# Attention layers with written-out items and moved work slots, and a last stage with more sequences in flight

### What is the reference?

```python
def layer(xc, p):
    qs = (xc @ wq.T).reshape(B, S, H, 2, F)
    ks_ = (xc @ wk.T).reshape(B, S, H, 2, F)
    scores = jnp.einsum('bqhif,bkhif->ibhqk', qs, ks_) * F ** (-0.5)
    atts = jax.nn.softmax(scores, axis=-1)
    att = atts[0] - dw * atts[1]
    vs = (xc @ wv.T).reshape(B, S, H, D // H)
    o = jnp.einsum('bhqk,bkhe->bqhe', att, vs)
    o = o / jnp.sqrt(jnp.mean(o * o, axis=(-2, -1), keepdims=True) + RMS_EPS) * rw
    xa = (o.reshape(B, S, D) @ wo.T + bob) * (1.0 - dw)
    xc = xa + xc
    h = _layernorm(xc, g1, bn1)
    h = jax.nn.gelu(h @ w1.T + bb1, approximate=False)
    xc = h @ w2.T + bb2 + xc
    return (xc, None)
...
h = h + _L1_attn_ref(_layernorm(h, axis=-1), ...)
h = h + _L1_ffn_ref(_layernorm(h, axis=-1), L1_ffn_weight, L1_ffn_bias)
```

### What does the change do?

- Attention layers: the loop over pairs of items is gone, all 64 items are written out, and waits are on constants. The PSUM bank of a tile is its running number modulo 3.
- The four parts of the second MLP product (`down`) go from slots 1, 3, 5, 7 to 5, 8, 10, 13, and wait for the copy of the values. The value projection goes from slot 13 (for the next item) to slot 61 (for the item after it), and ScalarE's copy of it stands right behind the first exponential of the next item. The slots between move by two to five, and the operations on VectorE and ScalarE with them.
- Last stage: the loop is written out, buffers are 4 or 8 deep instead of 1 or 2, the steps of a sequence are spread over eight turns, and the two scalings of the norms go from VectorE to ScalarE, with scale and shift made on GpSimd.

```diff
+DOWN_SLOTS = (5, 8, 10, 13)
 UP_SLOTS = (44, 48, 51, 54)
...
-        def walk(eng, item):
-
-            for i in range(2):
-                item(i, i)
-            with eng.Fori(1, ITEMS // 2 - 1) as pair:
-                for par in range(2):
-                    item(pair * 2 + par, par, inner=True)
-            for i in range(ITEMS - 2, ITEMS):
-                item(i, i % 2)
-
...
-                if maxima:
-                    load_value_weights(it + 1)
                 if projections:
+                    load_value_weights(it + 2)
                     load_projection_inputs(it + 2)
...
-                pe.wait_ge(exp_done, count(t - 1 if par == 0 and n < 2 else t - 2))
+                pe.wait_ge(exp_done, count(t - 2))
...
-                if n in (1, 3, 5, 7) and tail_end:
-                    down(it - 2, wt[par], n // 2, oq_taken, 4 * it - 1)
-                if n == 10 and tail:
-                    turn_quad(it - 1, 3, x2_done if tail_end else oq_taken, it - 1 if tail_end else 4 * it - 1)
-                if n == 13 and maxima:
-                    values(it + 1, oq_taken if tail else k_out, 4 * it if tail else 2)
-                if n == 16 and projections:
-                    turn_x(it + 2)
-                if n == 19 and tail:
-                    turn_o(it - 1, xt_done if projections else v_done if maxima else oq_taken,
-                           it + 3 if projections else it + 2 if maxima else 4 * it)
-                if n == 22 and projections:
+                if n in DOWN_SLOTS and tail_end:
+                    down(it - 2, wt[par], DOWN_SLOTS.index(n), v_done if maxima else oq_taken, it + 2 if maxima else 4 * it - 1)
+                if n == 15 and tail:
+                    turn_quad(it - 1, 3, x2_done if tail_end else v_done, it - 1 if tail_end else it + 2)
+                if n == 18 and projections:
+                    turn_x(it + 2, oq_taken if tail else v_done, 4 * it if tail else 2)
+                if n == 22 and tail:
+                    turn_o(it - 1, xt_done if projections else oq_taken, it + 3 if projections else 4 * it)
+                if n == 25 and projections:
                     project(it + 2, 0, ot_done if tail else xt_done, it if tail else it + 3)
-                if n == 25 and tail:
+                if n == 28 and tail:
                     project_o(it - 1, w, q_out if projections else ot_done, it + 3 if projections else it)
-                if n == 28 and projections:
+                if n == 31 and projections:
                     project(it + 2, 1, x1_done if tail else q_out, it if tail else it + 3)
-                if n == 31:
+                if n == 34:
                     turn_quad(it, 0, k_out if projections else x1_done, it + 3 if projections else it)
...
-                if n == 58:
+                if n == 57:
                     turn_quad(it, 2, u_in_done if tail else oq_taken, HT * it if tail else it * 4 + 2)
                 if n == 3 and tail:
                     weigh_values(it - 1, 1 - par, STEPS - 1)
-
-            def item(it, par, inner=False):
-                tail, tail_end, maxima, projections = runs(it, inner)
+                if n == 61 and projections:
+                    values(it + 2, oq_taken, it * 4 + 3)
...
+                    exps(it, m)
+                    if m == 0 and maxima and tail:
+                        keep_values(it + 1, 1 - par)
                     if m == 4 and tail:
                         copy_quad(it - 1, 3)
-                    if m == issued(13) - 1 and maxima:
-                        keep_values(it + 1, 1 - par)
-                    if m == issued(16) - 1 and projections:
+                    if m == issued(18) - 1 and projections:
                         copy_x(it + 2)
-                    if m == issued(19) - 1 and tail:
+                    if m == issued(22) - 1 and tail:
                         scale_o(it - 1, w)
-                    if m == issued(22) - 1 and projections:
+                    if m == issued(26) - 1 and projections:
                         keep_projection(it + 2, 0)
-                    if m == issued(28) - 1 and projections:
+                    if m == issued(32) - 1 and projections:
                         keep_projection(it + 2, 1)
                     if m in (20, 36, 52):
                         copy_quad(it, m // 16 - 1)
                     if m == issued(41) - 1 and tail:
                         affine_h(it - 1, w)
                     for j, n in enumerate(UP_SLOTS):
-                        if m == issued(n) - 1 and tail:
+                        if m == min(issued(n + 1), TILES) - 1 and tail:
                             hidden(it - 1, w, j)
                 if tail:
                     gelus(it - 1)
...
-                    if n == 0:
+                        maximum(it + 1, n)
+                    if n == 1:
                         turn_maxima(it, 1)
-                    if n == 8 and tail_end:
+                    if n == DOWN_SLOTS[-1] + 1 and tail_end:
                         add_mlp(it - 2)
-                    if n == 11 and tail:
+                    if n == 15 and tail:
                         normalise(it - 1, 3)
-                    if n == 21 and tail:
+                    if n == 24 and tail:
                         sum_squares(it - 1)
-                    if n == 26 and tail:
+                    if n == 29 and tail:
                         add_attention(it - 1, (0, 1))
-                    if n == 27 and tail:
+                    if n == 30 and tail:
                         add_attention(it - 1, (2, 3))
-                    if n == 28 and tail:
+                    if n == 31 and tail:
                         statistics(it - 1)
-                    if n == 29 and tail:
+                    if n == 32 and tail:
                         moments(it - 1)
-                    if n == 32:
-                        normalise(it, 0)
                     if n == 33 and maxima:
                         turn_maxima(it + 1, 0)
-                    if n == 39:
+                    if n == 34:
+                        normalise(it, 0)
+                    if n == 38:
                         normalise(it, 1)
-                    if n == 59:
+                    if n == 57:
...
+    RING = 4
+    KEEP = 8
...
+        H_LAG, Y_LAG, R_LAG, F_LAG = 4, 6, 7, 8
+        SLOTS = SEQS + H_LAG
...
+            A = nc.scalar.activation
+
+            def scale_rows(dst, src, slot, first):
+
+                for a in range(QT):
+                    c = first + a
+                    last = A(dst[:, a, :], src[:, a, :], ACT.Identity, bias=shift[:, slot % RING, c:c + 1],
+                             scale=rstd[:, slot % RING, c:c + 1])
+                return last
+
+            for k in range(2, SLOTS + 2):
+                slot = k - 2
+                act.wait_ge(roots_done, slot + 1)
+                n = slot - H_LAG
+                if n >= 0:
+                    act.wait_ge(turned, upto(n - RING + 1))
+                    scale_rows(yn[n % RING], h3[n % KEEP], slot, QT).then_inc(yn_done, 1)
+                if slot < SEQS:
+                    act.wait_ge(gx_done, upto(slot - RING + 1))
+                    scale_rows(xn[slot % RING], xf[slot % RING], slot, 0).then_inc(xn_done, 1)
+                if n >= 0:
+                    act.wait_ge(turned, n + 1)
+                    act.wait_ge(y_ready, upto(n - 1))
+                    nc.scalar.copy(yT[n % 2][:], turn_ps[:]).then_inc(yT_done, 1)
...
+            for k in range(1, SEQS + F_LAG):
+                slot, g, f = k - 1, k - 3, k - F_LAG
+                if slot < SLOTS:
+                    roots(slot)
+                if 0 <= g < SEQS:
+                    pool.wait_ge(xn_done, g + 1)
                     pool.nop(nofuse=True)
+                    if g == 0:
+                        pool.wait_ge(loaded, 32)
+                        pool.nop(nofuse=True)
+                    pool.wait_ge(h3_done, upto(g - RING + 1))
                     pool.nop(nofuse=True)
+                    G.tensor_tensor(xg[g % RING][:], xn[g % RING][:], par[:, GF0:GF0 + D].unsqueeze(1).to_broadcast([P, QT, D]),
+                                    ALU.mult).then_inc(gx_done, 1)
+                    pool.wait_ge(gx_done, g + 1)
                     pool.nop(nofuse=True)
+                    G.tensor_tensor(xg[g % RING][:], xg[g % RING][:], par[:, BF0:BF0 + D].unsqueeze(1).to_broadcast([P, QT, D]),
+                                    ALU.add).then_inc(xg_done, 1)
+                if f >= 0:
+                    pool.wait_ge(rounded, f + 1)
                     pool.nop(nofuse=True)
+                    pool.wait_ge(stored[f % 2], 16 * (f // 2))
                     pool.nop(nofuse=True)
+                    G.tensor_tensor(fin[f % 2][:], rq[f % RING][:], h3[f % KEEP][:], ALU.add).then_inc(fin_done, 1)
```

More of the change, by code:

```diff
@@ L291, in _ @@
             move_maxima(0, 0, 0)
-            walk(sp, item)
+            for it in range(ITEMS):
```

(200 more changed lines are left out.)

201 lines of the change are left out of this document (70 added, 131 removed).

### What did one profiled run look like?

The page is one execution under the profiler, slowest core; times in us unless marked ns, Lnnn a source line. Parts: engine busy times, 40 slices in busy tenths (PEclk is TensorE's granted clock), DMA queues, the critical chain, the costliest instruction groups (busy, mean ns, idle before and its releaser), DMA issues. The chain is left out here.

```text
span 5037.9 us, 104305 instructions
## 1 busy us (share of the span) xinstructions
PE 4021.4 (80%) x24162; PEld 1510.4 (30%) x24162; DVE 3649.2 (72%) x8352; ACT 3165.6 (63%) x5615; POOL 1805.6 (36%) x2539
## 2 busy tenths in 40 slices
PE   3554545899999998999999989989999989999822
PEld 1222212233333333333333333333333333333311
DVE  4666676777777777777777777777777777777456
ACT  1222322377777777777777777777777777777700
POOL 4333330233333333333333333333333333333234
PEclk6666766699999999999999999999999999999955
DMA  3121210322222222222222222222222222222011
GB/s 100 55 63 49 67 50 26 102 88 80 82 83 86 84 82 85 84 80 84 84 79 86 79 86 86 83 84 83 79 89 80 80 86 80 88 84 83 27 53 52
DMA packets 388031, 385.66 MB, mean 77 GB/s; under 512 B 104280, under 2 KB 341256, under 8 KB 385904
## 3 DMA queue, kind: packets, MB, share of 16 engines
q1 hardware_dynamic: 381472, 369.15, 23.5%
q0 software_dynamic: 6144, 12.60, 0.9%
HBM read 234.92 MB, written 146.53 MB: 76 GB/s over the span
## 5 line engine op out<-in xcount | busy, mean ns | idle before, releaser
L593 DVE TENSOR_REDUCE mx<-s_ps 128x1 f32<-128x512 f32 x4096 | 2610.8, 682 | 878.0 <-PE s_ps L325 816.4
L494 ACT ACTIVATE probs<-st_ps 128x512 f32<-128x512 f32 x4096 | 2233.1, 603 | 713.6 <-PE st_ps L313 707.0
L313 PE MATMUL st_ps<-q_ops,k_ops 51*128 51x512 bf16 x4096 | 1286.8, 390 | 69.2 <-ACT probs L494 50.5
L325 PE MATMUL s_ps<-k_ops,q_ops 48*128 48x512 bf16 x4096 | 1318.1, 393 | 11.7 <-DMA k_ops<-scr_k 5.3
L337 PE MATMUL o_ps<-probs,v_ops 128*32 128x512 f32 x8192 | 1112.7, 616 | 0.5 <-ACT oT_raw L499 0.4
L313 PEld LDWEIGHTS st_ps<-q_ops,k_ops 51*128 51x128 bf16 x4096 | 292.3, 94 | 1310.2 <-ACT probs L494 1047.8
L405 PE MATMUL work_ps<-wt,u 128*128 128x128 f32 x2048 | 385.2, 347 | 157.8 <-ACT u L537 157.8
L732 POOL CAST m_parts<-mxT 128x32 bf16<-128x32 f32 x128 | 26.8, 209 | 1134.7 <-DVE mxT L599 1134.7
L405 PEld LDWEIGHTS work_ps<-wt,u 128*128 128x128 f32 x2048 | 328.4, 244 | 307.3 <-issue 294.2
L762 POOL TENSOR_SCALAR o_neg<-o_norm,ndw 128x512 f32<-128x512 f32 x64 | 99.7, 1557 | 709.5 <-DVE o_norm L610 709.5
L325 PEld LDWEIGHTS s_ps<-k_ops,q_ops 48*128 48x128 bf16 x4096 | 288.9, 94 | 118.7 <-DVE mx L593 101.3
(11 more groups left out here) (191 smaller groups left out, 4385.8 us busy)
## 6 DMA issues: line engine op xcount, KB each, us to landing
scr_q<-parts SPq DMA_DIRECT2D x384, 128.0 KB, 1.9
scr_k<-parts SPq DMA_DIRECT2D x384, 128.0 KB, 1.9
q_ops<-scr_q SPq DMA_DIRECT2D x512, 96.0 KB, 2.2
k_ops<-scr_k SPq DMA_DIRECT2D x512, 96.0 KB, 2.3
wt<-in_w_tail SPq DMA_DIRECT2D x64, 708.0 KB, 4.4
xs<-x_hist SPq DMA_DIRECT2D x64, 256.0 KB, 2.7
xt<-x_hist SPq DMA_DIRECT2D x64, 256.0 KB, 2.7
x_hist<-x SPq DMA_DIRECT2D x64, 256.0 KB, 2.1
```

The source lines that it names most:

```text
L313: mm(st_ps[bank(par, n)][:], k_ops[par][rows, g // 2, kt * P:(kt + 1) * P], q_ops[par][rows, g // 2, :], start=True, stop=True).then_inc(s ...
L325: mm(s_ps[bank(1 - par, n)][:], q_ops[par][rows, g // 2, qt * P:(qt + 1) * P], k_ops[par][rows, g // 2, :], start=True, stop=True).then_in ...
L494: A(probs[:, s % 4, n % 4, :], st_ps[bank(par, n)][:], ACT.Exp, scale=SCALE).then_inc(exp_done, 1)
L593: V.reduce_max(mx[:, f, c:c + 1], s_ps[bank(1 - par, n)][:], AX.X).then_inc(s_taken, 1)
```

### How fast was the old version?

| what | value |
|---|---|
| time, median of 3 runs | 5039.63 us (5030.24 to 5052.16) |
| profiled execution | 5039.67 us, span 5037.9 us |
| TensorE / VectorE / ScalarE / GpSimd busy | 4021.4 / 3649.2 / 3165.6 / 1805.6 us |
| 2120 to 3000 us (attention layers): TensorE / VectorE / ScalarE / GpSimd | 795.99 / 669.37 / 671.58 / 316.81 us of 880, mean granted TensorE clock 0.96 |
| 4880 to 4990 us (last stage): TensorE / VectorE / ScalarE / GpSimd | 26.21 / 81.36 / 4.68 / 49.83 us of 110 |
| exponential, mean of one | 603 ns |

### What happened to the run time?

Run time went up by 4.5%.

The changed kernel takes 5270.2 us (median of 4 runs, 5259.32 to 5274.42), the kernel before 5040.8 us (median of 4, 5030.24 to 5052.16). The ratio is 1.0451, with a 95% interval from 1.0424 to 1.0479: 229 us slower.

What follows compares the result with a forecast made beforehand. TensorE was taken to set the layers' pace, busy nine tenths of the time. Net about 1.4 us per item times 62 items (+87 us) and -60 us in the last stage turned 5040 into about 5067 us, range 4975 to 5140.

Steps and rivals of the forecast that it cites:

- The last stage: After the layers: pipelined over 16 sequences, scalings handed from VectorE to ScalarE; about 140 instead of 200 us, -60 us.
- The loop: Attention layers: writing out the items saves the loop's branch, about 0.35 us per item.
- The two stops at an item's start: TensorE stands some 4 us for the first exponential, 1.2 us behind the values' copy; idle 2.9 to 5.3 us.
- The second product taken out of the Gelu's time: Item's start: moved to slots 5 to 13, the second MLP product no longer fills the hole; TensorE stands some 4 us.
- A longer low clock: Attention layers: TensorE's clock stays low for longer, adding 0.1 us per item.
- Taken back: Later in each item: 0.8 us less waiting, mostly the fourth quad's turn on the MLP sum, given three slots of slack.
- The way to the other side: Layers: later waits clear, constant semaphore values shorten hand-overs, no net loss; only the last stage counts, 4980 us; faster 0.28.

### Why was the prediction right in direction and wrong in size?

The forecast was slower, 5067 us, 27 more than before; measured are 5270.2, 229 more. The main cause of the outcome is the place of ScalarE's copies in its queue. The copies empty the buffer that TensorE's next product needs, and the exponentials queued behind a waiting copy stand with it. With the copy of the values moved from behind the first to behind the fourth exponential of an item, alone, the kernel took 5077.1 us (193 less); with six copies of projections and hidden parts put one exponential earlier, back at their product's own step, alone, 5125.95 us (144 less); with both, and every slot of TensorE left as the change has it, 4988.95 us, which is 281 us less and below the 5041 of the kernel before. With the slots put back too it took 4950.43 us, so once the copies stand right the moved slots cost only 39 us. These shares depend on the order: with the slots put back and the six copies left late it took 5017.36 us, 253 less, but that takes the copy of the values away from the item's start as well.

The miss of 203 us lies in the attention layers: an item grew by 4.60 us, and I had forecast 1.4. The forecast's terms one by one:

- **The last stage: right in size, in part by luck.** I forecast 60 us less, from 6.5 to 7 us of work per sequence for VectorE and for GpSimd; from the last Gelu to the end it is 67.7 us less. But a sequence takes 8.0 us in the steady part, with VectorE busy for 7.97 of them and GpSimd for 7.41: some operations got slower (last section), which I had put at nothing. Before, the last sums of two neighbouring sequences started 12.57 us apart (at 4899.91 and 4912.48 us).
- **The loop: right in size, not in kind.** I put its branch at 0.35 us per item, a price that no row or run shows by itself. With slots and copies put back, which leaves the written-out items, the banks by running number and two slots near an item's end, an item took 59.23 us against 59.61. Most of this is not a cost of every item: between 1200 and 4600 us TensorE stood four times at an item's start in the kernel before, 16.7 us in 57 items or 0.29 us per item, released by nothing that the profile shows, and with the items written out it did not. Why it stood is open.
- **The two stops at an item's start: right.** I forecast TensorE's waits there to grow from about 2.9 to 5.3 us per item; the waits for the Gelu and the exponentials went from 3.47 (0.29 of it those four stops) to 5.48, with stops of 4.33 and 1.25 us where I had some 4 and 1.2. The Trainium skill, "ScalarE: Activation LUTs", section "What ACT_TABLE_LOAD costs", says that a switch of tables takes a load of about 1283 ns and a drain of about 1380 ns, 2.66 us in all. This case agrees on the load, 1.28 us, but not on the sum: from the end of one exponential to the start of the next lie 4.53 us with a Gelu of 1.91 in between, so two switches together took 2.62 us. The measurement decides.
- **The second product taken out of the Gelu's time: right that TensorE stands, but this is not the loss.** With ScalarE's copies moved, the 4.3 us stop stayed and the kernel still ended at 4989 us, below the 5041 before. The product runs later, at a higher clock: its matmuls took 315 ns on average in that run, 332 with the slots put back too and 348 in the kernel before. The net price of the moved slots is 0.6 us per item.
- **A longer low clock: right in the sum, by luck.** I gave it 0.1 us per item, and TensorE's busy time per item went from 53.95 to 54.01 us. But two effects cancel in it that I did not name. With the second stop taken away alone, busy time per item was 52.16 us: 1.8 below the kernel before, 1.2 of which are the second product's own matmuls (296 ns instead of 348). The second stop took that back: with it the 9.5 us behind the table loads ran at a granted 0.50, without it at 0.82 (0.69 to 0.87 in the kernel before). So the second stop, which I had priced at its 1.2 us of idle time, cost 3.0 us per item, 1.2 idle and 1.9 of longer busy time (rounded).
- **"Taken back", 0.8 us of later waits: the step that failed.** I forecast that the waits behind an item's start would shrink by 0.8 us per item. They grew by 2.5, from 2.2 to 4.7. That is 3.3 us the wrong way, 62 x 3.3 = 205 us, the size of the miss. The one wait that I had followed did shrink: the turn of the fourth quad waited 0.29 us for the MLP sum instead of about 1. My reason for it was miscounted, since the turn now stands two slots behind the product's last part (13 and 15) and stood three behind it before (7 and 10); what lies between them now is a weighing of 1.06 us. But I did not follow the copies after it. `work_ps` is one buffer, so a product waits for ScalarE's copy of the one before, and the change put the copies of projections and hidden parts one exponential later. New waits came to 1.29 us (hidden parts), 0.80 and 0.69 us (turns of a quad) and 0.49 us (turn of the output, with seven steps instead of nine behind the quad). With the six copies alone put back the waits behind the item's start came down to 2.7 us, and the time by 144 us.
- **The way to the other side,** that later waits clear and constants in place of registers shorten hand-overs, so that the layers lose nothing and 4980 us are left, did not come about: later waits grew.

### What carries over to other kernels?

When work is moved between slots of a kernel whose engines run in program order, follow each result to the operation that empties its buffer, and ask what stands ahead of that operation in its own queue: here one copy, three exponentials too early, cost 193 us, and six copies one exponential too late 144 us (together 281, since the two are not independent). A copy that waits for another engine belongs behind the work that is ready, above all right after a gap in which every queue has run dry. Where a stop is followed by little work and a second stop, look at the granted clock of the stretch after it before pricing it by its idle time.

### What did the runs show of the hardware that was not expected?

In the pipelined last stage some of VectorE's operations got slower. Timeline of the changed kernel there:

```profile
5170.45 1.26 POOL L1676 TENSOR_TENSOR f_xg<-f_xn,f_par 128x512 f32<-128x512 f32 x1
...
5170.80 1.20 DVE L1618 TENSOR_SCALAR f_rq<-f_rq 128x512 f32<-128x512 f32 x1
5171.86 1.27 POOL L1680 TENSOR_TENSOR f_xg<-f_xg,f_par 128x512 f32<-128x512 f32 x1
...
5172.21 1.20 DVE L1625 TENSOR_SCALAR f_rq<-f_rq 128x512 f32<-128x512 f32 x1
5173.08 1.45 POOL L1687 TENSOR_TENSOR f_fin<-f_rq,f_h 128x512 f32<-128x512 f32 x1
...
5173.62 1.46 DVE L1634 TENSOR_TENSOR f_rq<-f_rq,f_yb 128x512 f32<-128x512 f32 x1
```

The same two scalings took 427 ns each in the kernel before, the subtraction 692. Here each starts while an operation of GpSimd runs and ends 0.28 to 0.55 us after it. The Trainium skill, "SBUF — State Buffer", section "SBUF: two separate sides", says that an operation of VectorE in a two-port mode or with two inputs in SBUF shares a pair of ports with GpSimd, and that whichever starts first holds the pair for its whole instruction while the other blocks. The rows fit that. The same trace has the other case too: in the stage's last turns no operation of GpSimd runs beside the three, and they took 0.43, 0.43 and 0.69 us again (from 5258.71, 5259.17 and 5259.64 us), so the company makes the difference and not the changed code. That it is the ports is not shown. VectorE sets the stage's pace: in one period of 8.01 us it is busy 7.97 us, 2.3 of them by this, although it has handed 49 us of scalings to ScalarE. GpSimd is busy 7.41 us of the period, so by estimate at most 0.6 us per sequence could be won without it.

The second surprise is the price of the low clock after the item's start: a second stop of 1.25 us cost 1.9 us of TensorE's busy time per item beside its own length. The clock in this stretch was granted at 0.50 with both stops and at 0.82 with the first alone.
